# One step less of lag for the turned x1, a new order of the transposes, and a projection eviction ahead of the exponentials

### Which function is being tuned?

```python
# reference, cut
q = linear(layernorm(x), wq, bq); k = linear(ctx, wk, bk); v = linear(ctx, wv, bv)   # heads of 16
weights = softmax(einsum('bhid,bhjd->bhij', q, k) / 4)
x = x + tanh(g_xattn) * linear(einsum('bhij,bhjd->bhid', weights, v), wo, bo)
x = x + tanh(g_ffn) * (layernorm(x) @ (ternary(wf) * mean|wf|).T)
```

### Which lines change?

The turn of x1 and the feed-forward lag 20 steps instead of 21, so there is one step less in all, and x_all has 26 slots instead of 27. The turn of x1 comes after the turn of x and ctx on TensorE, ScalarE and VectorE; on VectorE it also comes after the transpose of attn. ScalarE evicts the first projection chunk of a step before the exponentials instead of after them.

```diff
--- before.py
+++ after.py
@@ -22,13 +22,13 @@
 
 
 
-LAG = dict(ln1=0, turn=1, project=5, score=13, value=14, out=19, x1t=21, ffn=21)
+LAG = dict(ln1=0, turn=1, project=5, score=13, value=14, out=19, x1t=20, ffn=20)
 
 CHUNKS = ((0, 1), (2, 3), (4,), (5,))
 
 AHEAD = 4
 C_AHEAD = 2
-SLOTS = 27
+SLOTS = 26
 
 
 def gated_block(nc, x, ctx, g_xattn, g_ffn, wq, bq, wk, bk, wv, bv, wo, bo, wf, out, q_dram, k_dram, v_dram,
@@ -439,12 +439,6 @@
                 write_chunk(g, c)
 
             def step(s):
-                o = at(s, "x1t")
-                if o is not None:
-                    act.wait_ge(x1_turned, o + 1)
-                    if o >= 2:
-                        act.wait_ge(ffn_done, o - 1)
-                    act.activation(x1_t[:, o % 2, 0, :], p_x1t, ACT.Copy).then_inc(x1_hi, 1)
                 t = at(s, "turn")
                 if t is not None:
                     g = t // GROUP
@@ -459,8 +453,16 @@
                 if s == 4:
                     weight_hi(1)
                     weight_hi(2)
+                o = at(s, "x1t")
+                if o is not None:
+                    act.wait_ge(x1_turned, o + 1)
+                    if o >= 2:
+                        act.wait_ge(ffn_done, o - 1)
+                    act.activation(x1_t[:, o % 2, 0, :], p_x1t, ACT.Copy).then_inc(x1_hi, 1)
                 n = at(s, "project")
                 chunks = () if n is None else CHUNKS[n % GROUP]
+                for c in chunks[:1]:
+                    keep_chunk(n // GROUP, c)
                 e = at(s, "score")
                 if e is not None:
                     act.wait_ge(probs_turned, e + 1)
@@ -473,7 +475,7 @@
                         act.activation(probs_t[:, e % 2, :, half, :],
                                        p_turn.rearrange("p (k i) -> p k i", i=HEADS), ACT.Exp,
                                        bias=half_bias[:, half:half + 1]).then_inc(exp_done, 1)
-                for c in chunks:
+                for c in chunks[1:]:
                     keep_chunk(n // GROUP, c)
                 if s == 7:
                     weights_of()
@@ -581,12 +583,6 @@
                     dve.tensor_tensor(attn[:, :].rearrange("p (k d) -> p k d", d=HD), out3[:, :, 0:HD],
                                       recip[:, :].rearrange("p (k a) -> p k a", a=1).to_broadcast([P, 16, HD]),
                                       ALU.mult).then_inc(attn_kept, 1)
-                o = at(s, "x1t")
-                if o is not None:
-                    dve.wait_ge(x1_hi, o + 1)
-                    dve.tensor_tensor(x1_t[:, o % 2, 1, :], p_x1t, x1_t[:, o % 2, 0, :].bitcast(F32),
-                                      ALU.subtract).then_inc(x1_lo, 1)
-                if v is not None:
                     g = v // GROUP
                     dve.wait_ge(attn_kept, v + 1)
                     if v == 0:
@@ -602,6 +598,11 @@
                     dve.wait_ge(xc_hi, t + 1)
                     dve.tensor_tensor(xc_t[:, g % 2, 1, :, o:o + L], tr_bank(t)[:, :].rearrange("p (b l) -> p b l", b=2 * KC),
                                       xc_t[:, g % 2, 0, :, o:o + L].bitcast(F32), ALU.subtract).then_inc(xc_lo, 1)
+                o = at(s, "x1t")
+                if o is not None:
+                    dve.wait_ge(x1_hi, o + 1)
+                    dve.tensor_tensor(x1_t[:, o % 2, 1, :], p_x1t, x1_t[:, o % 2, 0, :].bitcast(F32),
+                                      ALU.subtract).then_inc(x1_lo, 1)
                 o = at(s, "out")
                 if o is not None:
                     dve.wait_ge(out_done, o + 1)
@@ -727,16 +728,6 @@
                 v = at(s, "value")
                 if v is not None:
                     values(v)
-                o = at(s, "x1t")
-                if o is not None:
-                    pe.wait_ge(x1n_ready, o + 1)
-                    if o >= 1:
-                        pe.wait_ge(x1_lo, o)
-                    if begun(s - 1, "score") > 0:
-                        pe.wait_ge(exp_done, 2 * begun(s - 1, "score"))
-                    for kc in range(KC):
-                        last = pe.transpose(p_x1t[:, kc * L:(kc + 1) * L], x1n[:, o % 2, kc * P:kc * P + P], ident[:, :])
-                    last.then_inc(x1_turned, 1)
                 t = at(s, "turn")
                 if t is not None:
                     if t == 0:
@@ -751,6 +742,16 @@
                         src = xn[:, t % 2, i * P:i * P + P] if i < KC else c_in[:, t % 4, (i - KC) * P:(i - KC) * P + P]
                         last = pe.transpose(tr_bank(t)[:, i * L:(i + 1) * L], src, ident[:, :])
                     last.then_inc(xc_turned, 1)
+                o = at(s, "x1t")
+                if o is not None:
+                    pe.wait_ge(x1n_ready, o + 1)
+                    if o >= 1:
+                        pe.wait_ge(x1_lo, o)
+                    if begun(s - 1, "score") > 0:
+                        pe.wait_ge(exp_done, 2 * begun(s - 1, "score"))
+                    for kc in range(KC):
+                        last = pe.transpose(p_x1t[:, kc * L:(kc + 1) * L], x1n[:, o % 2, kc * P:kc * P + P], ident[:, :])
+                    last.then_inc(x1_turned, 1)
                 o = at(s, "out")
                 if o is not None:
                     g, q = o // GROUP, o % GROUP
```

### What does the profiler show before the change?

How to read it: one execution, slowest core, us unless ns; L and a number is a source line. 1 busy time by engine, 2 the same in 40 slices (tenths; PEclk the granted TensorE clock), 3 DMA queues, 4 the chain that set the end, 5 groups by cost and what they waited for, 6 DMA issues and landing times.

```text
span 266.5 us, 7563 instructions
## 1 busy us (share of the span) xinstructions
PE 227.9 (86%) x2870; PEld 187.5 (70%) x2870; DVE 176.0 (66%) x448; ACT 97.3 (37%) x186; POOL 133.9 (50%) x302
## 2 busy tenths in 40 slices
PE   0588677999994999999999999999999279998573
PEld 0376565778873788888888888888887167875451
DVE  4556598447744586688668777755678338887372
ACT  4346235554541234433443434433333012231111
POOL 6665636633440555555555655453343324546482
PEclk9999689999999799999999999999999959999797
DMA  6578959895989298968897887779595330612411
GB/s 219 139 262 207 239 134 308 213 281 128 252 246 239 66 252 232 242 185 222 239 254 189 153 246 193 173 154 259 130 220 145 117 91 25 185 37 98 119 61 59
DMA packets 89060, 48.09 MB, mean 180 GB/s; under 512 B 71232, under 2 KB 84928, under 8 KB 89024
## 3 DMA queue, kind: packets, MB, share of 16 engines
q1 hardware_dynamic: 38272, 34.23, 45.0%
q10 hardware_dynamic: 50752, 13.37, 22.9%
HBM read 26.61 MB, written 20.97 MB: 179 GB/s over the span
## 4 chain that ended last, share of the span: by engine, by line
PE 66%; DMA 13%; DVE 8%; POOL 5%; issue 4%; ACT 2%; SPq 1%; ACTq 0%; POOLq 0%; DVEq 0%
PE p_proj L718 20%; PE p_score L666 11%; PE p_value L698 10%; PE p_out L762 8%; DMA scratch_attn<-attn_t 5%; PE p_ffn L780 5%; PE p_tr L752 4%; DMA attn_in<-scratch_attn 4%; PE p_tx L738 4%; PE p_tx L681 3%; DVE v_z L495 2%; DMA scratch_v<-nat 2%; DMA x_all<-in_x 2%; POOL ln_c L343 2%; ACT x_t L447 1%
## 5 line engine op out<-in xcount | busy, mean ns | idle before, releaser
L341 POOL TENSOR_SCALAR ln_c<-mv 128x1 f32<-128x1 f32 x64 | 14.5, 226 | 108.5 <-DVE mv L616 74.7
L473 ACT ACTIVATE probs_t<-p_tx,half_bias 128x256 f32<-128x256 f32 x64 | 26.9, 473 | 62.5 <-PE p_tx L681 62.5
L762 PE MATMUL p_out<-wo_t,attn_in 128*128 128x256 f32 x128 | 36.0, 406 | 13.4 <-DMA attn_in<-scratch_attn 13.4
L343 POOL TENSOR_TENSOR ln_c<-ln_c,neg_half 128x1 f32<-128x1 f32 x64 | 36.3, 568 | 5.3
L438 ACT ACTIVATE nat<-p_proj,bias_col 128x512 f32<-128x512 f32 x48 | 33.6, 700 | 14.4 <-PE p_proj L718 8.2
L666 PE MATMUL p_score<-k_z,q_z 128*32 128x64 f32 x1024 | 37.0, 297 | 0.0
L698 PE MATMUL p_value<-v_z,probs_t 128*32 128x68 f32 x1024 | 36.5, 295 | 0.4 <-ACT probs_t L473 0.4
L762 PEld LDWEIGHTS p_out<-wo_t,attn_in 128*128 128x128 f32 x128 | 22.9, 200 | 16.4 <-DMA attn_in<-scratch_attn 14.2
L447 ACT ACTIVATE x_t<-p_tx 128x256 fp32r<-128x256 f32 x32 | 12.3, 383 | 59.5 <-PE p_tx L738 59.5
L666 PEld LDWEIGHTS p_score<-k_z,q_z 128*32 128x32 f32 x1024 | 28.5, 143 | 5.6 <-issue 2.7
L698 PEld LDWEIGHTS p_value<-v_z,probs_t 128*32 128x32 f32 x1024 | 30.4, 126 | 1.1 <-ACT probs_t L473 0.6
(11 more groups left out here) (83 smaller groups left out, 354.4 us busy)
## 6 DMA issues: line engine op xcount, KB each, us to landing
x_all<-in_x SPq DMA_DIRECT2D x32, 128.0 KB, 3.2
scratch_q<-nat ACTq DMA_DIRECT2D x16, 256.0 KB, 4.2
scratch_k<-nat ACTq DMA_DIRECT2D x16, 256.0 KB, 3.3
q_z<-scratch_q SPq DMA_DIRECT2D x16, 256.0 KB, 4.6
scratch_v<-nat ACTq DMA_DIRECT2D x16, 256.0 KB, 4.1
k_z<-scratch_k SPq DMA_DIRECT2D x64, 64.0 KB, 3.8
v_z<-scratch_v SPq DMA_DIRECT2D x32, 128.0 KB, 2.7
scratch_attn<-attn_t SPq DMA_DIRECT2D x8, 512.0 KB, 4.2
```

The lines of the kernel that those rows point to most:

```text
L343: nc.gpsimd.tensor_tensor(c[:, 1:2], c[:, 0:1], neg_half[:, :], ALU.pow).then_inc(chain, 1)
L473: act.activation(probs_t[:, e % 2, :, half, :], p_turn.rearrange("p (k i) -> p k i", i=HEADS), ACT.Exp, bias=half_bias[:, half:half + 1]). ...
L762: last = pe.matmul(p_out[:, 0:D], attn_in[:, g % 2, kc, q * P:q * P + P], wo_t[:, kc * D:(kc + 1) * D], start=(kc == 0), stop=(kc == KC - 1))
```

### How fast was the old version?

| | us |
|---|---|
| median of 3 runs | 270.42 (268.36 to 270.56) |
| the profiled execution's own time | 268.36 |
| its span in the trace | 266.5 |
| TensorE matmul busy | 227.9 (86%) |
| TensorE weight load busy | 187.5 (70%) |
| VectorE busy | 176.0 (66%) |
| GpSimd busy | 133.9 (50%) |
| ScalarE busy | 97.3 (37%) |

### What did the forecast say?

TensorE was taken to set the pace, so its added waits lengthen steps: 6 + 5 + 6.6 + 1.4 = 19 us, less a little absorbed by attn round trips, giving about 288 us, range 279 to 296.

### Did it help?

The edit cost 4.5% of the run time.

With the change the kernel took 282.56 us (median of 4 runs, 280.95 to 283.58) against 270.49 us before (4 runs). The ratio is 1.0453, 95% interval 1.0373 to 1.0532: slower by 12.1 us. The profiled execution took 280.6 us, its span is 278.9 us.

The account below looks back on a forecast made before the run.

Parts of the forecast that it names:

- The exponentials behind the eviction: ScalarE evicts the first projection chunk first, so value matmuls wait 0.5 us in each of 12 one-chunk steps with scores: 6 us.
- a little: Unsized deduction from the 19 us sum: part of the added time is absorbed by the waits for the attn round trips.
- The nine steps after the projections: Steps of 4.3 us each after the projections were to grow by 0.6 us a step: 5 us.
- Both named reasons: In those nine steps: x1's turn waits for the previous step's normalization; VectorE transposes attn (0.63 us) before x1's low part.
- The last four tiles: At the end, tile 28's turn precedes tile 29's output matmuls, so tiles no longer overlap, 4.8 us each: 6.6 us more.
- The parts of the forecast stretch: Last group to end: three tiles of 4.8, 4.3 to normalized, 2.6 to last add's end, 2.2 store; given as 23.6 us.
- The start of the last group: The same wait for normalization, ahead of tile 28's output matmuls, was to add about 1.4 us.

### Why was the prediction right, and where one step failed?

The main cause of the measured 12 us is the end: with lag 20 the turn of x1 of a tile waits for the normalization of this same tile, whose output matmuls ran just before, and it stands ahead of the next output matmuls in TensorE's queue, so the last group of four tiles runs as one serial chain. From the last value matmuls to the end the changed kernel took 36.7 us, the one before 26.4: 10.3 of the 12.4 us between the two traces. With the lag set back to 21 for the last steps (from step 47 on), and nothing else, the kernel took 272.16 us instead of 282.56, a ratio to before of 1.0049 (1.0000 to 1.0099).

The forecast was slower, 288 us within 279 to 296; measured were 282.56 us. Its sum was 6 + 5 + 6.6 + 1.4 = 19 us, the traces show 0 + 2.3 + 8.4 + 1.9, less 0.2. Two terms were 6 and 2.7 us too large and two 1.8 and 0.5 us too small; that the total came within 5.4 us is in part luck.

- **The exponentials behind the eviction, 6 us: this step failed.** The stall and its size are as forecast: TensorE's value matmuls waited 6.2 us in 13 waits for the exponentials, and a step with one projection chunk took 0.54 us more (6.32 instead of 5.78). What failed is "That is 0.5 us in each of the 12 one-chunk steps that have scores: 6 us" as a term of the end's time: on balance the order cost nothing. With the exponentials alone put first again the kernel took 283.81 us, no less, and TensorE's wait for attn's return from HBM grew from 3.2 to 8.7 us (13.4 before the change). Two things work there. TensorE was idle ahead of these output matmuls anyway, and a delay ahead of that only shortens the idle time, as long as the data do not come later by as much. And the data came hardly later, in part because the eviction that now runs first lets the last store of v go sooner, behind which attn's store has to wait: 1.36 us ahead of the value matmuls of tile 23 instead of 0.15 us after them. No run separates the two; the second one the prediction did not have. It did name the waits for attn's return, but let them absorb "a little" where nothing of the 6 us was left. The page before showed 13.4 us of idle time ahead of the output matmuls; it should have been set against the term.
- **The nine steps after the projections, 5 us: right by step, with too many steps counted.** The step between two value matmuls grew by 0.46 us (4.31 to 4.77), where 0.6 was taken. But one of the waits for attn's return lies among these nine, and at the value matmuls of tile 26, behind it, the changed kernel was 0.2 us ahead. Only the five steps behind it counted, 2.3 us. Both named reasons held, and they did not add: with only VectorE's order put back the kernel took 285.80 us (no gain), with only the lag put back the step stayed at 4.77 us, with both it was 4.31 and the kernel took 270.97 us, ratio 1.0029 (0.9990 to 1.0068).
- **The last four tiles, 6.6 us: right, and too small.** 25.5 us passed instead of 17.1, which is 8.4. (The parts of the forecast stretch add up to 23.5 us, where it has 23.6.) From one tile's output matmuls to the next 4.8 us were forecast; it was 5.44, 4.75 and 5.44 us, and then 9.9 us to the end, forecast as 9.1. A part of this is TensorE's clock. The trace gives, for the last group (stretch, its length, busy us of PE and PEld with counts, of DVE, ACT and POOL, granted clock, DMA share, GB/s), before and then after:

```profile
249.40:266.50 17.10, 11.05 (x50) 8.35 (x50) 8.75 (x23) 1.92 (x5) 7.82 (x18) 0.82 0.16 52
```

```profile
253.40:278.90 25.50, 12.97 (x45) 9.48 (x44) 8.69 (x22) 1.92 (x5) 7.95 (x19) 0.63 0.08 27
```

  The granted clock was 0.63 of full speed instead of 0.82, so more of this stretch ran at 1.2 GHz instead of 2.4, and the same four output matmuls took 1.91 us at 253.39 and 263.58, which begin the two long spacings, but 1.03 us at 258.83 and 269.02. The idle time ahead of each tile's turn and output matmuls was 2.0 to 2.4 us. The Trainium skill (TensorE: Matmul & The Clock Gate, "Part 1: The HAM clock gate") says that the throttled state is the default and that activity releases it; these two stretches agree: TensorE was busy for 51% of the one with 0.63 (12.97 of 25.50 us) and for 65% of the one with 0.82 (11.05 of 17.10 us).
- **The start of the last group, 1.4 us: right in kind, 0.5 us too small.** It began 11.2 us after the last value matmuls instead of 9.3, held by the turn of tile 27 and no more by its DMA: 1.9 us.

When TensorE puts the output matmuls of the last steps ahead of the turn, and VectorE the residual ahead of x1's low part, the kernel takes 277.36 us: 5 us back, not all, since the feed-forward then stands in the same place as the turn did.

Left open: why attn came back from HBM at nearly the same time, for output matmuls at 214.8 and 215.0, though the changed kernel issued its store 2.3 us later. The store landed after 5.7 us in the one profile and 3.3 in the other, with other transfers under way; each is one profile, and no run here changed those transfers.

### What carries over to other kernels?

Before a stall is added to a sum, look for the next wait on the same engine, and for whether what it waits for gets later too: if it does not, only what exceeds that wait is paid, and here the stalls behind the last such wait were paid in full. Look also at what the reordering brings forward, here a store that later transfers queue behind. A pipeline lag is slack for latency: where steps are long one less cost nothing measurable here, but at the end, where steps get short, it can put a whole chain (here 3.1 us of residual, statistics and normalization) between two matmul groups that had overlapped; a lag can be shorter in the middle than at the end. If two limits are found at the same step, price them as the larger one, and expect nothing from removing either alone.

### What was unexpected of the hardware?

A store issued from ScalarE's queue held up its next activation by 0.50 us in the steady steps (eviction 168.01 to 168.71, issue at 168.74 for 0.37, exponentials at 169.21), more than the 0.38 us of the activation that writes x1. Where no store stood between two activations, as ahead of the eviction at 167.50 in the kernel before, the second began with no gap. The Trainium skill (Perfetto Trace Analysis, "What "DMA-bound" means") says that such a slice on the issuing engine's track is descriptor generation and not data movement; the trace agrees, as the slice is 0.37 us and these stores landed only after a median of 3.5 us.
